# Top-2 experts: every expert on every token, or sorted blocks of 256 tokens with one expert each

**Profile.** How to read it: one execution, slowest core, us unless ns; L and a number is a source line. 1 busy time by engine, 2 the same in 40 slices (tenths; PEclk the granted TensorE clock), 3 DMA queues, 4 the chain that set the end, 5 groups by cost and what they waited for, 6 DMA issues and landing times.

```text
span 1654.4 us, 32958 instructions
## 1 busy us (share of the span) xinstructions
PE 1591.4 (96%) x13294; PEld 1034.5 (63%) x13294; DVE 1185.8 (72%) x2537; ACT 904.4 (55%) x1329; POOL 173.6 (10%) x244
## 2 busy tenths in 40 slices
PE   5889999999999999999999999999999999999999
PEld 3534666556765666656766567665666556665676
DVE  6787777767686776957768678676777677686644
ACT  4126654566545655466554665446654566546665
POOL 2300111000300003001020010200121000300000
PEclk9999999999999999999999999999999999999999
DMA  4302001100201002010020100210011100200000
GB/s 157 90 1 65 2 22 48 49 1 1 60 10 49 1 1 68 1 49 1 1 68 2 49 1 1 68 38 12 2 40 29 49 2 1 68 1 11 1 11 11
DMA packets 25276, 47.32 MB, mean 29 GB/s; under 512 B 7410, under 2 KB 17138, under 8 KB 23844
## 3 DMA queue, kind: packets, MB, share of 16 engines
q1 hardware_dynamic: 15584, 27.75, 6.0%
q0 software_dynamic: 6048, 9.25, 2.4%
q10 hardware_dynamic: 3492, 8.21, 1.4%
HBM read 19.82 MB, written 6.29 MB: 16 GB/s over the span
## 4 chain that ended last, share of the span: by engine, by line
PE 66%; DVE 25%; issue 4%; ACT 3%; POOL 1%; DMA 1%; SPq 0%; DVEq 0%; ACTq 0%
PE ps L443 20%; PE ps L739 14%; PE ps L684 10%; DVE mx L1188 7%; PE ps L478 6%; DVE room L1375 4%; DVE acc L1359 3%; PE ps L624 3%; PE ps L531 2%; PE ps L518 1%; PE ps L450 1%; PE ps L651 1%; PE ps L482 1%; DVE u L1058 1%; PE ps L652 1%
## 5 line engine op out<-in xcount | busy, mean ns | idle before, releaser
L914 ACT ACTIVATE room<-ps,b_sb 128x512 f32<-128x512 f32 x384 | 263.1, 685 | 430.7 <-PE ps L443 430.7
L739 PE MATMUL ps<-wout_h,room 128*128 128x192 f16 x3072 | 458.7, 246 | 0.0
L1375 DVE SCALAR_TENSOR_TENSOR room<-room 128x512 f16<-128x512 f32 x384 | 262.9, 688 | 183.7 <-ACT room L922 181.4
L739 PE MATMUL ps<-wout_l,room 128*128 128x192 f16 x1536 | 377.5, 246 | 0.0
L739 PEld LDWEIGHTS ps<-wout_h,room 128*128 128x128 f16 x3072 | 285.8, 98 | 35.5 <-issue 3.2
L894 ACT ACTIVATE room<-ps 128x1024 f32<-128x1024 f32 (+3 forms) x288 | 224.8, 811 | 149.6 <-PE ps L482 112.2
L1188 DVE TENSOR_REDUCE mx<-ps 128x2 f32<-128x1024 f32 (+3 forms) x288 | 265.5, 952 | 35.4 <-PE ps L628 18.3
L922 ACT ACTIVATE room<-room 128x512 f16<-128x512 f32 x384 | 241.9, 630 | 33.9 <-PE ps L739 0.4
L684 PE MATMUL ps<-room,v 128*64 128x512 f32 (+3 forms) x1152 | 231.7, 486 | 1.0 <-DVE o L1320 1.0
L739 PEld LDWEIGHTS ps<-wout_l,room 128*128 128x128 f16 x1536 | 150.2, 98 | 27.1
L624 PE MATMUL ps<-qk 96*128 96x512 f16 (+3 forms) x576 | 151.9, 330 | 12.9 <-DVE mx L1188 9.6
(11 more groups left out here) (203 smaller groups left out, 2319.7 us busy)
## 6 DMA issues: line engine op xcount, KB each, us to landing
xc<-x_ch SPq DMA_DIRECT2D x8, 768.0 KB, 5.7
qk<-qk_all SPq DMA_DIRECT2D x96, 64.0 KB, 2.4
out<-acc ACTq DMA_DIRECT2D x16, 384.0 KB, 2.3
qk<-qk_all POOLq DMA_DIRECT2D x93, 64.0 KB, 2.5
xt<-x_tok SPq DMA_DIRECT2D x7, 768.0 KB, 7.0
qk<-qk_all POOLq DMA_DIRECT2D x96, 32.0 KB, 2.0
qk<-qk_all SPq DMA_DIRECT2D x93, 32.0 KB, 2.4
room<-w_in SPq DMA_DIRECT2D x2, 1024.0 KB, 13.6
```

The lines of the kernel that those rows point to most:

```text
L739: mm = pe.matmul(dst, hid[:, s, tok], w[:, n, :], start=(k == 0 and m == 0 and t % 2 == 0), stop=False, skip_group_check=True)
L914: act.activation(h32[:, i % N_H, :], ps[:, H_BANK[i], :], ACT.Gelu, scale=1 / (U_SCALE * W_SCALE), bias=b1_sb[:, n:n + 1])\
L1375: V.scalar_tensor_tensor(out=h_l[:, s, :], in0=h32[:, s, :], scalar=A_SCALE, in1=h_h[:, s, :], op0=ALU.mult, op1=ALU.subtract)\
```

**Timings so far.**

| what | us |
|---|---|
| median of 3 runs | 1654.23 (1654.21 to 1656.11) |
| span of the profiled execution | 1654.4 |
| TensorE matmul busy | 1591.4 (96%) |
| VectorE busy | 1185.8 (72%) |
| ScalarE busy | 904.4 (55%) |
| GpSimd busy | 173.6 (10%) |
| chain that ended last: TensorE, VectorE, issue, ScalarE | 66%, 25%, 4%, 3% |
| traffic between memory and core | 47.32 MB, mean 29 GB/s |

**Task.**

```python
x = x + conv_block(group_norm(x))                       # "front" of the kernel
t = tokens(x);  t = t + attention(layer_norm(t))        # "attend"
u = layer_norm(t)                                       # the kernel's u
probs = softmax(u @ gate_w + gate_b)
topk_vals, topk_idx = jax.lax.top_k(probs, 2)
mask = sum(one_hot(topk_idx, 4), axis=-2)
masked = probs * mask / (sum(probs * mask) + 1e-09)
h = gelu(einsum('bsd,edh->ebsh', u, w1) + b1)           # 4 experts, 192 -> 768
y = einsum('ebsh,ehd->ebsd', h, w2) + b2                # 768 -> 192
out = t + einsum('bse,ebsd->bsd', masked, y)
```

**Change tried.** The core first writes one record for each expert (both weights in high and low parts, and the biases) to memory, 128 rows of 9,624 bytes. After an image's gates are known, the kernel counts the tokens of each expert with small matmuls, gives every pair of token and expert a row of a table in memory, each expert's rows beginning at a multiple of 256, and scatters the normalized tokens there (16 indirect transfers of 128 rows). The table has 11 blocks of 256 rows, whatever the gates are. A block brings its tokens (256 KB) and its expert's record (1,203 KB, an indirect transfer into one of three buffers), is transposed by TensorE, and goes through three units, each of two chunks of 128 hidden values for 256 tokens. An output block is copied out of PSUM by ScalarE and stored to a second table; 16 indirect transfers gather an image's outputs, and VectorE adds them with their gates, for most images during an attention two images on. Nine of an image's eleven blocks run in the next image's window: the window of image 0 has two blocks, those of images 1 to 6 eleven, and the last one twenty. The steps of the front are spread over the window by a table (PACE). The diff, cut to its core:

```diff
--- before.py
+++ after.py
...
-COL_W1 = COL_GATE + EXPERTS
-IN_COLS = COL_W1 + EXPERTS * HID
-OUT_CHUNKS = CHUNKS + 2
+IN_COLS = COL_GATE + EXPERTS
+I32 = mybir.dt.int32
+BLK = 256
+BT = BLK // P
+NBLK = 2 * N // BLK + EXPERTS - 1
+BLOCKS = B * NBLK
+ROWS_OF_IMAGE = NBLK * BLK
+UNITS = HC // 2
+R_W1H, R_W1T, R_W1L, R_W2H = 0, HID, 2 * HID, 3 * HID
+R_W2L = R_W2H + HC * C
+R_B2 = R_W2L + HC * C
+R_B1 = R_B2 + C
+REC = R_B1 + 2 * HC
+N_WB = 3
...
-           {"wo": 4, "residual": 4, "norm": 6, "turn": 9, "high": 9, "low": 9, "scores": 10,
-            "gate": 10, "best": 13})
+           {"wo": 3, "residual": 3, "norm": 5, "turn": 7, "high": 7, "low": 7, "scores": 8,
+            "gate": 8, "best": 10, "route": 12})
...
+PACE = ((0, 0), (3, 1.5), (12.5, 9.5), (31, 18), (47.5, 33.5), (60, 46))
+COMBINE_AT = (8, 10, 12, 14)
+LAST_COMBINE_AT = (45, 47, 49, 51)
+def paced(step):
+    for (a, fa), (b, fb) in zip(PACE, PACE[1:]):
+        if step <= b:
+            return fa + (step - a) * (fb - fa) / (b - a)
+    return step
...
+class Window:
...
+    def __init__(self, img):
+        first = max(0, NBLK * img - LATE)
+        end = NBLK * (img + 1) - LATE if img < B - 1 else BLOCKS
+        self.img = img
+        self.blocks = range(first, end)
+        self.n = UNITS * len(self.blocks)
...
+    def turn_step(self, g):
+        return self.first_step + max(0, UNITS * (g - self.blocks[0] - 1) + 1)
+    def out_step(self, g):
+        return self.first_step + UNITS * (g - self.blocks[0]) + 2 * UNITS
...
+            def load_block(g):
+                img, j = divmod(g, NBLK)
+                if j == 0 or g == 1:
+                    sp.wait_ge(scattered, at(scattered, img, whole(scattered)))
+                if g >= 2:
+                    sp.wait_ge(turned, g - 1)
+                sp.dma_start(ub[g % 2][:, :, :], rows_of_block(us, img, j)).then_inc(tok_in[g % 2], 16)
+            def store_block(g):
+                img, j = divmod(g, NBLK)
+                sp.wait_ge(y_used, g + 1)
+                sp.dma_start(rows_of_block(ys, img, j), y_sb[g % 2][:, :, :]).then_inc(y_out[g % 2], 16)
...
+                done = BLOCKS_BEFORE[img]
+                for i in range(w.steps + F_LAG):
+                    following.until(i)
+                    for g in w.blocks:
+                        if w.turn_step(g) == i and g + 2 < BLOCKS:
+                            load_block(g + 2)
+                    for g in w.blocks:
+                        if w.out_step(g) == i:
+                            store_block(g)
+                            done = g + 1
+                    if img == B - 1 and i == LAST_COMBINE_AT[-1] + 1:
+                        store_image(img - 1)
+                following.finish()
+                for g in range(done, w.blocks[-1] + 1):
+                    store_block(g)
...
                                  slice((b * TB + t) * P, (b * TB + t + 1) * P), True)
                 mm.then_inc(gate_ps, 1)
+                if b == 0:
+                    return
+                yield when["route"]
+                route_bank = WINDOWS[img].bank[("route", img)]
+                slot_free(img, ("route", img))
+                pe.wait_ge(chosen_ready, at(chosen_ready, img, NB))
+                pe.matmul(ps[:, route_bank, 0:NT * EXPERTS], tri16[:, :],
+                          chosen[:, :, :].rearrange("p t e -> p (t e)"), start=True, stop=False,
+                          skip_group_check=True)
+                for t in range(NT):
+                    mm = pe.matmul(ps[:, route_bank, (t + 1) * EXPERTS:(NT + 1) * EXPERTS], ones16[:, :],
+                                   chosen[:, t:t + 1, :].broadcast_to([P, NT - t, EXPERTS]),
+                                   start=False, stop=(t == NT - 1), skip_group_check=True)
+                mm.then_inc(place_ps, 1)
...
-            def experts(img, following):
-
-                def hidden(i):
...
+            def window(img, following):
+                w = WINDOWS[img]
+                def turn(g):
+                    slot_free(img, ("turn", g))
+                    bank = w.bank[("turn", g)]
+                    pe.wait_ge(tok_in[g % 2], 16 * (g // 2 + 1))
+                    for t in range(BT):
+                        for c in range(2):
+                            mm = pe.transpose(ps[:, bank, c * BLK + t * P:c * BLK + (t + 1) * P],
+                                              ub[g % 2][:, t, c * P:(c + 1) * P], ident)
+                    mm.then_inc(turned, 1)
+                def hidden(unit):
+                    g, k = divmod(unit, UNITS)
+                    slot_free(img, ("unit", unit))
+                    bank = w.bank[("unit", unit)]
+                    if k == 0:
+                        pe.wait_ge(turn_lo, g + 1)
+                        pe.wait_ge(w_in[g % N_WB], 16 * (g // N_WB + 1))
+                    rec, high, low = wb[g % N_WB], uhs[g % 2], uls[g % 2]
+                    for c in range(2):
+                        col = (2 * k + c) * P
+                        for n, (part, a, half) in enumerate(((R_W1H, high, 0), (R_W1L, high, 0), (R_W1H, low, 0),
+                                                             (R_W1T, high, 1), (R_W1T, low, 1))):
+                            mm = pe.matmul(ps[:, bank, c * BLK:(c + 1) * BLK], rec[:, part + col:part + col + P],
+                                           a[:, half, :], start=(n == 0), stop=(n == 4))
+                    mm.then_inc(h_ps, 1)
...
+                def expert_out(unit):
+                    g, k = divmod(unit, UNITS)
+                    if k == 0:
+                        if g == w.blocks[0]:
+                            pe.wait_ge(gate_used, at(gate_used, img, 1))
+                        if g >= 2:
+                            pe.wait_ge(y_used, g - 1)
+                    pe.wait_ge(h_lo, unit + 1)
+                    rec, s = wb[g % N_WB], unit % N_H
+                    for c in range(2):
+                        n = 2 * k + c
+                        for t in range(BT):
+                            dst = ps[:, 2 + g % 2, t * C:(t + 1) * C]
+                            tok = slice(c * BLK + t * P, c * BLK + (t + 1) * P)
+                            for m, (hid, part) in enumerate(((h_h, R_W2H), (h_h, R_W2L), (h_l, R_W2H))):
+                                mm = pe.matmul(dst, hid[:, s, tok], rec[:, part + n * C:part + (n + 1) * C],
+                                               start=(n == 0 and t == 0 and m == 0), stop=False,
+                                               skip_group_check=True)
+                            if n == HC - 1:
+                                mm = pe.matmul(dst, b2_ones[:, :], rec[:, R_B2:R_B1],
+                                               start=False, stop=True, skip_group_check=True)
+                    mm.then_inc(f2_done, 1)
...
-
-                def expert_out(i):
...
-                        dst = ps[:, 2 + t // 2, (t % 2) * C:(t % 2 + 1) * C]
-                        tok = slice(t * P, (t + 1) * P)
-                        for m, (hid, w) in enumerate(((h_h, wout_h), (h_h, wout_l), (h_l, wout_h))):
-
-                            mm = pe.matmul(dst, hid[:, s, tok], w[:, n, :],
-                                           start=(k == 0 and m == 0 and t % 2 == 0), stop=False,
-                                           skip_group_check=True)
-                        if k == HC - 1:
-
-                            mm = pe.matmul(dst, b2_ones[:, :], b2_sb[:, e * C:(e + 1) * C],
-                                           start=False, stop=True, skip_group_check=True)
-                            if t == TB // 2 - 1:
-                                mm.then_inc(y_half, 1)
-                    mm.then_inc(f2_done, 1)
...
+                def outputs(g):
+                    act.wait_ge(f2_done, UNITS * (g + 1))
+                    if g >= 2:
+                        act.wait_ge(y_out[g % 2], 16 * (g // 2))
+                    act.activation(y_sb[g % 2][:, :, :].rearrange("p t c -> p (t c)"), ps[:, 2 + g % 2, 0:BT * C],
+                                   ACT.Copy, scale=1 / (A_SCALE * W_SCALE)).then_inc(y_used, 1)
...
+                        if img == 0:
+                            act.wait_ge(stage_lo, n_pieces)
...
+                        act.wait_ge(h_ps, unit + 1)
+                        if unit >= N_H:
+                            act.wait_ge(h_lo, unit - N_H + 1)
+                        for c in range(2):
+                            half = slice(c * BLK, (c + 1) * BLK)
+                            ins = act.activation(h32[:, s, half], ps[:, w.bank[("unit", unit)], half], ACT.Gelu,
+                                                 scale=1 / (U_SCALE * W_SCALE),
+                                                 bias=bias1(g)[:, 2 * k + c:2 * k + c + 1])
+                        ins.then_inc(h_act, 1)
+                        if unit >= N_H:
+                            act.wait_ge(f2_done, unit - N_H + 1)
...
```

(190 more changed lines are left out.)

535 lines of the change are left out of this document (330 added, 205 removed).

**After the run.** Run time went up by 15.8%.

The changed kernel takes 1918.66 us (median of 4 runs, 1913.39 to 1919.22) where the kernel before took 1655.17 beside it: a ratio of 1.158, 95% interval 1.156 to 1.160. It is slower by 263 us. The forecast was 1575, with a range up to 1670.

What follows compares the result with a forecast made beforehand. TensorE was taken to bound the window. The sum was 1654 - 120 (images 1 to 6) - 53 (image 0) + 84 (last window) + 10 (setup, first scatter, held-up heads) = 1575 us, range 1500 to 1670.

Steps and rivals of the forecast that it cites:

- its sum: Full windows of images 1 to 6: TensorE 147.90 us, less 31, plus 5 and a few small matmuls, some 119 needed, 128 estimated.
- 31 us of units go: Full windows: 33 units an image for 48, 15 x 2.07 us off TensorE's chain.
- 5 us of transpositions come: Full windows: a transposition for each of 11 blocks, 0.44 us each on TensorE.
- the forecast 20 us off: Windows of images 1 to 6: estimated at 128 us each, 6 x 20 = 120 us saved.
- 84 were forecast: Last window: 60 units in 20 blocks, 191 us for 106.6, so 84 given back.
- The pace of 8.3 us a block: Last window: transfers set the pace, a record taking about 8 to 9 us; 20 x 8.3 = 166 us.
- The end after the last unit was put at 25 us: Last window: storing, gathering and adding behind the last block, 25 us.
- 53 were forecast: Image 0's window: keeps 6 units, the front's own chain sets it, 53 us saved.
- the 95 us forecast for the front alone: Image 0's window: its length by estimate, set by the front's own chain.
- 10 allowed for several things together: Setup, the first scatter and held-up head transfers may cost 10 us more.
- The way to a slower kernel that was named, 1849 us: Records land in 16 us: full windows stay near 148, the last takes 345; any slower result had chance 0.18.

**Why the prediction was wrong.**

**The main cause.** Call full windows the six stretches between two attentions in which the experts' units run beside the next image's front (154.5 us each before, 166.4 after, in the mean). The prediction took TensorE to bound them and had them fall by 20 us, from its sum: 31 us of units go, 5 us of transpositions come, and some 9 us are left for waits. That step failed: the units taken away had mostly filled waits for the next image's front, and the change added waits of its own. In a full window of the changed kernel TensorE is busy for 135.7 of 166.6 us and idle for 31. (The sum, 150.4 - 31 + 5 in these stretches, gave some 124 us of work; the clock, further down, adds to it.) A window also has to be long enough for the next image's front, which goes step by step from TensorE to ScalarE to VectorE and back, in the same in-order engines as the units.

In the kernel before, the units filled the waits of the front: TensorE was busy for 150.4 of 154.5 us. Leaving out a quarter of them in that kernel, 25 us of TensorE's work, shortened a window by 13.3 us only, to 141.2 (one run), while the last window, which has no front beside it, lost the whole 25. The change then put more steps into the engines' order. Starting from the changed kernel's 166.4 us for a full window, leaving out the reloads of the expert records took off 6.9 us, leaving out the blocks' transpositions and token loads as well took off 14.7, leaving out the routing as well 3.2, and 141.6 was left, although TensorE was busy there for 5 to 6 us less than in the 141.2 of the kernel before with a quarter of its units left out. So the change's own steps put back 25 us where about 13 had gone, and instead of the forecast 20 us off there are 12 more, six times: 71 us lost where 120 were to be saved. That is 191 of the 342 us between the forecast of 1575 and the span of 1917.3.

**The transposition of a block was priced by TensorE alone.** The prediction put it at 0.44 us, 5 us a window. Each one is a round trip: TensorE transposes, ScalarE makes the high part, VectorE the low part, and only then TensorE can begin the block; on the way it stands in each engine's order ahead of steps of the front. Measured by leaving them out, together with the blocks' token loads, they cost 14.7 us a window. How much of this is waiting, for the engines or for the PSUM bank that each transposition takes in turn with the units, and how much the engines' added work was not separated; TensorE's busy time fell by about 7 us of the 15.

**The attention was taken as unchanged; the six of images 2 to 7 lost 73 us together.** VectorE adds the gathered outputs of an earlier image there, and twice in an attention it stood waiting for gathers that GpSimd issues at about 1.26 us for each 128 rows. Behind it waited the normalization, and behind that TensorE, whose granted clock fell: of the 12.2 us that one such attention grew, 4.7 are TensorE's waits and 7.6 the same matmuls at a clock of 0.85. With the last two additions moved from steps 12 and 14 to 17 and 20, and nothing else changed, the kernel took 1866.76 us and an attention 46.2 instead of 55.3, beside 43.2 in the kernel before. This was not in the sum at all.

**The last window: 110 us more where 84 were forecast (220.2 us after, 110.2 before).** That it has 60 units and ends with stores, gathers and additions was right. The pace of 8.3 us a block was derived from a record that lands in 8 to 9 us; it was some 9.2 (about 184 us for the twenty). A record lands in 6.4, yet ten of the twenty blocks waited for theirs, 28.7 us together. Four of these waits, 23.8 us, followed loads that stood 5 to 9 us in GpSimd's order after their buffer was free, three of them behind eight scatters or gathers. Leaving the reloads out shortened this window by 37 us. The end after the last unit was put at 25 us and took 32. By the Trainium skill, page "DMA: Bandwidth & Descriptors", section "Anatomy of one DMA — SWDGE (gpsimd) path", a transfer on GpSimd's path takes about 2.0 us and its bytes over 436,000 per us, which would be an estimated 4.8 us for a record of 1,231,872 bytes; here the median is 6.4, so the measurement is what counts.

**The first image's window: 17 us less where 53 were forecast (138.0 us after, 154.8 before).** It has 6 units for 48. That its units would not set it was right; the 95 us forecast for the front alone, an estimate behind which no row stood, were too short for the front as it ran. The granted clock was 0.70 here, and matmuls of the front ran slower at it than before. Eight matmuls of the convolution (busy us, mean ns), first in image 1's window of the kernel before, at a clock of 1.00, then here:

```profile
L518 PE MATMUL ps<-xs,wc_h 96*96 96x512 f16 x8 | 3.0, 379 | 0.0
```

```profile
L721 PE MATMUL ps<-xs,wc_h 96*96 96x512 f16 x8 | 5.1, 638 | 0.6 <-DVE xs L1449 0.6
```

How long the front takes alone at a clock of 1.00 no run shows. The same front limits the full windows, where the prediction did not apply it.

**The setup: 22 us, and 4 more in the first two attentions, with 10 allowed for several things together.** TensorE waited 19.6 us for the first image's heads, whose transfers shared the time with record stores, later weights and the two 2,816 KB fills. No run separated these, so which of them holds the heads up is argued from the trace, not shown.

**The way to a slower kernel that was named, 1849 us, came nearer in time, but not in mechanism.** It needed records that land in 16 us. They land in 6.4, and the kernel without record reloads still takes 1839.9 us.

**The granted clock gave some of it.** It was 1.00 in the windows and attentions of the kernel before; in the changed kernel it is 0.93 in a full window, 0.85 in an attention, 0.88 in the last window and 0.70 in the first image's. Where the attention's waits went, its clock returned to 1.00. So it fell where TensorE had begun to wait, and the matmuls between the waits took longer. Over a full window of 166.6 us a clock of 0.93 costs TensorE at most 0.07 x 166.6 = 12 us, an estimate from that row, and as much as such a window grew. With the reloads, the transpositions and the routing left out the clock was 0.98, so up to some 9 of the 25 us that came back may be the clock's. Its share was not measured by itself.

**What to carry to other kernels.**

When one stage's work is interleaved with another stage's dependent chain, taking work out of the first can save much less than the work's own time (here 13 of 25 us): remove the work crudely in the old kernel first and read the window, before building what is to replace it. Price a new step by its whole round trip through the engines, and by what stands behind it in each engine's order, and not by the busy time of one engine. A transfer's consumer belongs as far behind its issue as the schedule allows, above all on an engine that a critical stage also uses, and a load that is needed soon does not belong behind a row of others on the queue that issues it.

**What the runs showed of the hardware.**

- An indirect transfer of 128 rows keeps GpSimd busy for about 1 us, with little difference by what the rows hold: 966 ns in the mean for gathers of 768-byte rows, 1035 for records of 9,624-byte rows.
- Moving 236 MB in a launch instead of 47, 123 GB/s in the mean, did not slow the instructions of VectorE and ScalarE where they can be compared: the maxima on VectorE took 950 ns in the mean after and 952 before, the exponentials on ScalarE 811 in both. GpSimd was busy for 515 us instead of 174 beside them.
- A GELU of 256 columns takes 471 ns where one of 512 takes 685. Two halves in a row overlap and keep ScalarE busy for 839 ns (221.4 us for 264 pairs), so splitting one costs ScalarE some 150 ns.
